# Mixing products behind the projection and the second tile, in the steps with tiles

### What does this kernel compute?

```python
x = x + attn(wkv(x, fside, fside, w1, u1, cond), Wq, Wk, Wv, Wo, ...)
x = x + ffn(wkv(x, fside, fside, w2, u2, cond), weight, bias)

# in attn, per batch and head
scores = einsum('bhqd,bhkd->bhqk', q, k) / sqrt(D)
attn = softmax(scores)                    # subtracts the row maximum
std = einsum('bhqk,bhkd->bhqd', attn, v)  # the mixing products
```

### What was edited?

In steps with tiles and without input transposes, one tile instead of two stands ahead of what follows; the projection's slice comes next, then the second tile, then the mixing products, then the other tiles. In steps with tiles and with input transposes the projection's slice moves ahead of the first tile. Steps without tiles keep their order; so do steps without transposes that have no projection. The order changes in 17 steps of batch 0 and in 15 each of batches 1 and 2, 47 in all, 9 of them with input transposes.

```diff
                         tiles = score_tiles(b, g, s)
-                        early = 0 if fronts(slot_of(b, now)) else 2
+                        early = 0 if fronts(slot_of(b, now)) else 1
                         for i in tiles[:early]:
                             score_tile(b, g + 1, i)
-                        if s >= 1:
+                        if s >= 1 and not (early and tiles):
                             mix_values(b, g, s - 1)
-                        for i in tiles[early:early + 1]:
-                            score_tile(b, g + 1, i)
                         use, products, _ = window_at(b, now)
                         if use and use[0] == "v":
                             project_v(use[1], use[2], products=products)
                         elif use:
                             project_qk(use[1], use[2], products)
+                        for i in tiles[early:early + 1]:
+                            score_tile(b, g + 1, i)
+                        if s >= 1 and early and tiles:
+                            mix_values(b, g, s - 1)
                         for i in tiles[early + 1:]:
                             score_tile(b, g + 1, i)
```

### What does the profiler show before the change?

One profiled execution on the slowest core, in us unless ns is written; L12 is line 12 of the kernel. 1 busy time (PEld: TensorE's weight loads), 2 busy tenths in 40 slices (PEclk: granted clock), 3 DMA queues, 4 the chain that ended last, 5 costly groups with the idle time before them and its releaser, 6 DMA issues. The chain is left out here.

```text
span 785.6 us, 8644 instructions
## 1 busy us (share of the span) xinstructions
PE 669.5 (85%) x2970; PEld 293.2 (37%) x2970; DVE 589.7 (75%) x846; ACT 425.3 (54%) x611; POOL 88.5 (11%) x75
## 2 busy tenths in 40 slices
PE   2368988889989997899988998789998997899996
PEld 1124432233333354233333355333333354333244
DVE  3898898777777788877967788887867788656623
ACT  3457454545554553846564554765655453544733
POOL 3142220100000111200000011110000010000000
PEclk9988999789999999999999999999999999899999
DMA  9411340214030410232240410230330410133011
GB/s 251 166 45 36 80 121 14 67 28 108 28 81 28 122 40 15 81 93 57 52 108 28 109 52 15 82 93 21 75 89 20 95 53 1 54 81 82 1 41 53
DMA packets 64475, 52.39 MB, mean 67 GB/s; under 512 B 8240, under 2 KB 49456, under 8 KB 64432
## 3 DMA queue, kind: packets, MB, share of 16 engines
q1 hardware_dynamic: 53728, 47.37, 23.4%
q10 hardware_dynamic: 10704, 4.47, 2.3%
HBM read 22.33 MB, written 4.19 MB: 34 GB/s over the span
## 5 line engine op out<-in xcount | busy, mean ns | idle before, releaser
L1434 DVE TENSOR_REDUCE maxima<-scratch 128x1 f32<-128x512 f32 x256 | 170.3, 684 | 68.3 <-PE scratch L686 64.8
L1115 ACT ACTIVATE probs<-unit 128x1024 f32<-128x1024 f32 x128 | 130.0, 1020 | 134.6 <-PE unit L703 121.9
L686 PE MATMUL scratch<-stack 96*128 96x512 f32 x256 | 131.1, 537 | 22.6 <-DVE maxima L1434 17.7
L719 PE MATMUL mix_v<-probs,v_sb 128*32 128x512 f32 x512 | 137.5, 617 | 10.8 <-ACT probs L1115 9.0
L722 PE MATMUL mix_s<-probs,sum_w 128*32 128x512 f32 x512 | 137.6, 617 | 0.0
L562 POOL TENSOR_TENSOR num<-num,kt_sb 128x512 f32<-128x512 f32 x32 | 49.6, 1551 | 569.2 <-DVE num L1296 569.2
L703 PE MATMUL unit<-stack 97*128 97x512 f32 x256 | 100.1, 475 | 5.0 <-ACT v_sb L1054 2.6
L686 PEld LDWEIGHTS scratch<-stack 96*128 96x128 f32 x256 | 48.1, 189 | 125.1 <-DVE maxima L1434 69.0
L703 PEld LDWEIGHTS unit<-stack 97*128 97x128 f32 x256 | 43.3, 191 | 62.6 <-issue 44.0
L635 PE MATMUL unit<-wv_sb,h_all 128*128 128x512 f32 x128 | 65.3, 608 | 0.0
L623 PE MATMUL unit<-h_all,wq_sb 128*128 128x512 f32 x104 | 56.6, 626 | 4.1 <-ACT x L1037 2.6
(11 more groups left out here) (191 smaller groups left out, 1011.4 us busy)
## 6 DMA issues: line engine op xcount, KB each, us to landing
stack<-parts SPq DMA_DIRECT2D x192, 128.0 KB, 2.5
f_in<-in_fside_BxSxS SPq DMA_DIRECT2D x32, 256.0 KB, 3.0
x_in<-in_x SPq DMA_DIRECT2D x16, 256.0 KB, 3.4
x_res<-in_x SPq DMA_DIRECT2D x16, 256.0 KB, 2.9
out<-x ACTq DMA_DIRECT2D x16, 256.0 KB, 2.4
wq_sb<-in_L_attn_Wq SPq DMA_DIRECT2D x1, 1024.0 KB, 6.9
wk_sb<-in_L_attn_Wk SPq DMA_DIRECT2D x1, 1024.0 KB, 8.8
ratio<-in_L_ffn_weight SPq DMA_DIRECT2D x1, 1024.0 KB, 9.8
```

The costliest lines, as they stand in the source:

```text
L686: nc.tensor.matmul(dst[:], head[:, 0, P * t:P * t + P], head[:, 1, :], start=True, stop=True).then_inc(full, 1)
L719: nc.tensor.matmul(mix_v[64 * pr + D * j:64 * pr + D * j + D, :], v_sb[:, t, D * h:D * h + D], probs[:, slot(g, s), j, :], start=(t == 0), ...
L1115: nc.scalar.activation(probs[:, slot(g, s)], use.mem[:], ACT.Exp, scale=SCALE).then_inc(use.free, 1)
L1434: nc.vector.tensor_reduce(maxima[:, g % 2, i:i + 1], use.mem[:], AX.X, ALU.max).then_inc(use.free, 1)
```

### How fast was the old version?

| | |
|---|---|
| time, median of 3 runs | 787.33 us (786.85 to 788.58) |
| the profiled execution | 787.39 us, span 785.6 us |
| TensorE (PE) busy | 669.5 us, 85% |
| VectorE (DVE) busy | 589.7 us, 75% |
| ScalarE (ACT) busy | 425.3 us, 54% |
| GpSimd (POOL) busy | 88.5 us, 11% |

### What did the forecast say?

TensorE was taken to bound the time where the change acts, with short waits for VectorE. Terms of -5 - 2 + 4 = -3 us gave 784.3 us, range 779.0 to 790.5 us.

### Faster or slower?

Slower: a run takes 1.4% more time than it did.

The changed kernel is slower: 801.97 us (798.93 to 804.38, 4 runs) against 787.96 us for the kernel before beside it (786.85 to 789.84, 4 runs), a ratio of 1.0142 [1.0105, 1.0179]. 784.3 us was forecast, and 790.5 us was the upper end.

A forecast was written before the change was run, and what follows sets the result against it.

The forecast's parts named there:

- More even spacing in the 38 steps: In 38 steps without input transposes, more even tile spacing removes 5 us of the 17.7 us tiles wait on maxima.
- An earlier projection: Projections wait 2.6 us on ScalarE's copy; the new order was to remove 2 us of that.
- The transposes of the maxima and the bursts: Less work before the maxima's transpose, and three or four tiles together in 9 transpose steps: 4 us given back.
- The strongest way to slower: 9 group ends lose 0.68 us each, 9 front steps 1.31 us: 18 us, less 13 us; 792 us, slower 0.30.

### Why was the prediction wrong?

784.3 us was forecast, 3 us less than before, and 801.97 us was measured. The main cause of the measured outcome: in the 9 steps that begin with input transposes, the change put the projection ahead of every tile. VectorE then sits idle (2.95 us in such a step where it was 1.23 us), the tiles come in a bunch, and TensorE waits for their maxima (0.56 and 1.22 us inside one step). These 9 steps, changed alone, make the kernel 1.65% slower (ratio 1.0165 [1.0136, 1.0194], 13.5 us between the medians); the other 38, changed alone, make it 1.1% faster (0.989 [0.9851, 0.9929], 9.9 us between the medians). The pauses are paid twice, as waits and as lost clock: the mean granted clock went from 0.970 to 0.951 in the profiled executions.

The waits can be read from the traces without any price for the clock. Take one stretch from a step's first scores to the next step's, and compare only where both orders ran it at full clock. With the 9 steps alone changed, those nine sum to 45.36 us where they were 39.28 us, and in batches 1 and 2 each step 23 (of 32, counted from 0), which follows one of them, is 0.66 us longer; over the kernel that makes about +7.6 us. With the 38 alone changed it makes about -4.4 us. For the whole change it makes about +3.4 us, nearly the sum of the two. (Each kernel's own trace was used, for the two orders also the trace of the same kernel started later; 114 to 117 of 129 stretches can be compared so.)

What is left is the clock's. Of the 13.5 us lost by the 9 steps that is about 6 us, and of the whole change (11.6 us of span in the profiled executions, 14.0 us between the medians) roughly 7 to 10 us. (Of the 9.9 us won by the 38, some 4.4 us are waits and some 2 us go with a mean clock 0.003 higher; the rest is open.) These are estimates. They agree with a price from two steps that the kernel before ran once at full clock (10.66 us) and once at 0.86 (12.27 us), where the time lost was 0.94 of the lost share of clock: the lost share was (1 - 0.951) x 797.2 = 39.1 us after and (1 - 0.970) x 785.6 = 23.6 us before, and 0.94 of the difference is 14.6 us. That is on the high side, since where TensorE waits anyway a fall costs less: at the end of batch 1 a fall came with 0.62 us more for 1.71 us of lost share.

Not all of the lost clock lies where the order changed. Of the some 15 us more of lost share in the profiled execution after, 6.8 us lie in the 47 steps themselves, 1.4 us in the other attention steps, 4.9 us in the stretches that end the batches, and 2.0 us ahead of the first attention step, where the change cannot have been the cause. So the waits of the 9 steps are shown as a cause of lost time, and that they also lower the mean clock is shown by the runs' means (0.958 with the 9 alone, 0.965 before them); which single fall they cause is not.

The steps of the prediction, one by one:

- *More even spacing in the 38 steps takes 5 us of waits away.* Right in sign and about in size: with these alone changed the tiles' listed waits fell from 17.7 to 12.8 us, and the kernel was 9.9 us faster.
- *An earlier projection saves 2 of the 2.6 us that it waits for ScalarE's copy.* Wrong: that wait rose to 4.6 us, in the whole change and with the 38 steps alone. Its longest, 2.6 us, is new: in one step of batch 0 the projection, moved ahead of the mixing products, now reaches its buffer before ScalarE has emptied it. TensorE waits 2.56 us there (was 0.56 us), its clock falls, and the step takes 8.23 us where it took 5.03 us. This one step costs 3.2 us, where the whole term was to give 2.
- *The transposes of the maxima and the bursts give back 4 us.* This is the term that failed. The bursts alone cost 13.5 us, about 8 us of it in waits and the rest in clock. They were called something that the 9 steps "keep", but they grew: the tile that used to feed VectorE during the projection was taken away. The maxima's transposes lost 3.2 us in listed waits (5.9 to 9.1 us), as was feared.
- *The sum has no term for the clock.* The trace of before showed stretches at 0.87 to 0.89 (100 to 200 us) and 0.86 (steps 10 and 11 of batch 1), so there was a price to read and a risk to name. The clock's share of the change came to roughly 7 to 10 us.
- *The strongest way to slower*, 18 us lost at the steps with transposes and at the group ends, less 13 us won in the rest, named the right places. Its part for the 9 steps, 9 x 1.31 = 11.8 us, was close to the 13.5 us measured for them, but as waits alone, where the runs showed about 8 us of waits and the rest as clock, so the closeness is in part luck. Its part for the group ends counted 9 of them; in 3 of these the step before the end has transposes and keeps its last tile where it was, so only 6 lose the projection there. Without the clock it ended at 792 us, 10 us short.

How a fall looks is seen in the first tile step of a group in batch 2: after pauses of 0.56 and 1.22 us, with short products between, the clock fell, and the next scores took 1.05 instead of 0.63 us. The Trainium skill ("TensorE: Matmul & The Clock Gate", section "A second HAM failure mode: psum-queue depth-cycling") says that a kernel which cycles through PSUM banks can idle often enough between its groups of products for the clock to swing, though no idle time is long. This trace agrees: two scratch banks, and no pause above 1.22 us in the step.

With the maxima shortened to a quarter of their columns, the two orders drew the same mean clock (0.976) and stood 4.5 us apart instead of 14.0. So most of the clock's loss comes with the waits for slow maxima and not with the sequence of products as such. The exception is the one step whose projection waits for ScalarE: it took 8.18 us in the new order with short maxima too, with its clock fallen, and 5.02 us in the old.

What stays open: the waits of the two parts add up, but the clock does not. The mean clock was 0.965 before, 0.958 with the 9 steps alone, 0.968 with the 38 alone, and 0.952 with both. In the profiled execution after, the clock also fell in code that the change does not touch; this is the end of batch 1, before and then after (the third figure from the end is the granted clock):

```profile
433.43:495.30 61.87, 55.23 (x275) 29.26 (x273) 50.38 (x73) 31.59 (x48) 8.18 (x6) 1.00 0.23 58
```

```profile
440.22:502.71 62.49, 56.34 (x273) 30.17 (x272) 50.92 (x74) 31.64 (x48) 8.16 (x6) 0.97 0.22 58
```

A delay of 1.76 us at the start moved single falls to other steps but did not produce such a difference in time (793.38 us against 792.15 us, and 804.01 us in the new order, a ratio of 1.0139 where it was 1.0142), so a plain shift against the launch is not it. Why the two parts together fare worse than apart was not isolated. Which of the 9 steps cost most is seen in the trace with them alone changed: of their 6.1 us, 3.8 us lie in the 3 that are the first tile step of their group, with four tiles, 1.3 us in the 3 that are the last, and 1.0 us in the 3 between.

### What carries over to other kernels?

When a consumer engine works through results in a fixed order, give it one result before each long block of the producer's own work; filling the producer's queue with the block first idles the consumer and brings a bunch of waits behind it. Price such pauses twice on TensorE, as waits and as clock, by comparing repeats of the same step at both clock levels in the trace. When a change touches two kinds of steps, weigh each kind by itself: here one alone was worth -1.1% and the other +1.65%. And before moving work ahead, ask whether the buffer that it writes is free by then: one projection that was not cost 3.2 us.

### What did the runs show that was not expected?

**TensorE's clock can fall where no pause is longer than about 1 us.** In the kernel before, the same two steps had pauses of 0.55, 0.32 and 0.94 us in batch 2, where the clock held (10.66 us), and 0.55, 0.33 and 0.93 us in batch 1, where it fell behind the last of them (12.27 us). So such pauses can go with a fall, but they do not bring one each time; what decided between the two was not isolated.

**The list of a matmul's waits understates what the maxima cost.** It gave 17.7 us for the tiles before, yet with the maxima at 286 ns instead of 684 ns the profiled span fell from 785.6 to 752.5 us, while that list fell only to 5.1 us. The tiles' weight loads show more of it. Their waits before:

```profile
PEld scratch L686 <- DVE maxima L1434: 69.0, 94, 2.3
```

with short maxima in the old order:

```profile
PEld scratch L686 <- DVE maxima L1434: 40.6, 54, 1.9
```

and in the changed kernel with full maxima:

```profile
PEld scratch L686 <- DVE maxima L1436: 48.0, 69, 1.7
```

With short maxima it is 28.4 us less, and by the price above up to some 6 us of the 33.1 us are clock (lost share 23.6 us before, 0.023 x 752.5 = 17.3 us with short maxima). But the third row warns against taking this list for the cost: it fell by 21.0 us in a kernel that became slower. What a wait is worth was only told by the run that shortened the maxima. They are the lever of this stage: shortening them gave more than either order cost or gained.
